# Gate rows on ScalarE, direction products among the last gates, and four unread products at the start

## What was changed

The rows of the gate are made by ScalarE (four instructions for each group, each of 64 columns with the tanh as its scale) and no longer by VectorE in one instruction; the half that was added there is now the bias of the copy that takes the gate out. The direction weights and their product move from banks 6 and 7 early on TensorE to banks 4 and 5 among the last gates. The transposes that spread the second-layer scales move into the last turns of the expert loop, with the VectorE products that use them. GpSimd's clearing of the convolution's padding and its batch-norm terms move later. The orders of TensorE, VectorE and ScalarE up to the expert loop are rewritten, so that all statistics of block 3 stand ahead of the loop. TensorE begins with four products of the identity with itself, 128x512 each, whose result nothing reads.

```diff
# VectorE
-            def gate_rows(gr):
-                gs = group(gr)
-                dve.wait_ge(conv2_tanh, gr + 1)
-                v.scalar_tensor_tensor(out=gspread[:, gs, :], in0=over(g2[:, gs], GP), scalar=1.0,
-                                       in1=rep(half_ident[:, :].rearrange("p (o c) -> p o c", o=1), 1, GP),
-                                       op0=ALU.add, op1=ALU.mult).then_inc(gate_rows_ready, 1)
...
             moe_scale(b, 0)
-                if b == 0:
-                    moe_slots(3, 2, T2)
+                moe_scale(b, 1)
                 if b == NB - 2:
                     bias_columns()
                     shift_columns()
-                moe_scale(b, 1)
-                if b == 0:
-                    moe_aggr(3)
+                    scale_f2()
# ScalarE
+            def gate_rows(gr):
+                act_e.wait_ge(conv2_tanh, gr + 1)
+                for i in range(GP * gr, GP * (gr + 1)):
+                    last = s.activation(gspread[:, i, :], half_ident[:, :], ACT.Copy, scale=g2[:, i:i + 1])
+                last.then_inc(gate_rows_ready, 1)
+
             def gate_out(gr):
                 act_e.wait_ge(gate_in_psum, gr + 1)
-                s.activation(gate[:, group(gr), :].rearrange("p i c -> p (i c)"), bank[gr][:, 0:GP * C], ACT.Copy).then_inc(gate_ready, 1)
+                s.activation(gate[:, group(gr), :].rearrange("p i c -> p (i c)"), bank[gr][:, 0:GP * C], ACT.Identity,
+                             bias=pos_half[:, 0:1]).then_inc(gate_ready, 1)
...
-            evac_x(0)
             gate_relu(1)
             gate_tanh(1)
+            gate_rows(1)
+            evac_x(0)
             gate_out(1)
-            gelu(0, 0)
             tanh(0)
-            evac_x(1)
-            c_copy(0)
             gate_relu(2)
             gate_tanh(2)
+            gate_rows(2)
+            c_copy(0)
             gate_out(2)
+            evac_x(1)
             gate_relu(3)
+            gate_tanh(3)
+            gate_rows(3)
+            gelu(0, 0)
+            gate_out(3)
+            conv_weights_copy()
             tanh(1)
-            gate_tanh(3)
-            gate_out(3)
             evac_x(2)
             c_copy(1)
+            conv_product_copy()
# TensorE
             def wd_out():
                 pe.wait_ge(w_conv, W_CONV)
+                pe.wait_ge(rows_T_copied, 2 * NG - 1)
                 for k in range(4):
-                    last = t.transpose(bank[6][0:C, P * k:P * (k + 1)], wd[:, k, :], ident[:, :])
+                    last = t.transpose(bank[4][0:C, P * k:P * (k + 1)], wd[:, k, :], ident[:, :])
                 last.then_inc(conv_wT, 1)
...
             def conv_product():
                 pe.wait_ge(conv_wTs, 3)
                 for d in range(8):
-                    last = t.matmul(bank[7][:, C * d:C * (d + 1)], wdT[:, d, :, :].rearrange("p o c -> p (o c)"),
+                    last = t.matmul(bank[4][:, C * d:C * (d + 1)], wdT[:, d, :, :].rearrange("p o c -> p (o c)"),
                                     wcT[:, d, :], start=True, stop=True)
                 last.then_inc(conv_v, 1)
...
+            def scale2_out():
+                pe.wait_ge(bn_step, 10)
+                pe.wait_ge(c_copied, NB)
+                for k in range(KP):
+                    last = t.transpose(bank[7][:, P * k:P * (k + 1)], rep(bn2[:, 0, k:k + 1], 1, P), ident[:, :])
+                last.then_inc(s2_spread, 1)
...
+            def warm_clock():
+                pe.wait_ge(consts, 18)
+                four = rep(ident[:, :].rearrange("p (o c) -> p o c", o=1), 1, 4)
+                for n in range(4):
+                    t.matmul(bank[6].rearrange("p (o c) -> p o c", o=4), ident[:, :], four, start=True, stop=True)
+
+            warm_clock()
             pe.wait_ge(consts, 24)
             traces(0)
...
+            third(3)
+            gate_conv2(2)
+            moe_c(0)
+            fourth(3)
+            gate_spread(2)
             moe_x(1)
-            gate_conv1(2)
-            square(3, 3)
-            moe_c(0)
-            gate_conv2(2)
+            gate_conv1(3)
+            wd_out()
+            gate_conv2(3)
+            wc_out()
             moe_logits(1)
-            third(3)
-            gate_spread(2)
-            fourth(3)
-            gate_conv1(3)
+            gate_spread(3)
+            conv_product()
             moe_x(2)
-            gate_conv2(3)
-            gate_spread(3)
             moe_c(1)
             pe.wait_ge(gate_ready, 4)
             moe_first(0, 1)
-            pe.wait_ge(rows_T_copied, 2 * NG)
+            pe.wait_ge(conv_vs, 1)
             for b in range(NB):
...
                     if b + 2 < NB:
                         moe_logits(b + 2)
+                    elif b == NB - 2:
+                        scale2_out()
```

## What the kernel has to compute

```python
# stage 1: gate (cov = covariance of the normalised image, 64x64)
A = cov / normA
ZY = 0.5 * (I3 - A); Y = A @ ZY; Z = ZY
for _ in range(1, 4):
    ZY = 0.5 * (I3 - Z @ Y); Y = Y @ ZY; Z = ZY @ Z
y = mean(0.5 * Y @ (I3 - Z @ Y) * sqrt(normA), axis=-1)
y = sigmoid(conv2(relu(conv1(y))))          # 1x1 pixel: the centre tap
x = x + y * ln_c(x)
# stage 2: 8192 tokens, 8 experts, top 2
t = ln_t(x); out = t
for e in range(8):
    out = out + combine[:, e:e+1] * (gelu(t @ w1[e] + b1[e]) @ w2[e] + b2[e])
x = x + out
# stage 3: shifted copies in 8 directions, Wd for each, then Wc
x = x + concat([shift(ln_c(x), d) @ Wd[d] for d in range(8)]) @ Wc.T + bc
# stage 4: 8 experts of three layers, batch norms folded in, weights by softmax
x = x + ln_t(x) + experts(ln_t(x))
```

## The kernel as it stood

| what | value |
|---|---|
| median of 3 runs | 325.61 us (323.23 to 325.62) |
| the profiled execution, time | 324.87 us |
| the profiled execution, span | 323.0 us |
| mean granted TensorE clock | 0.966 |
| TensorE busy (products) | 280.5 us, 87% of the span |
| VectorE busy | 219.2 us, 68% |
| ScalarE busy | 147.7 us, 46% |
| GpSimd busy | 134.6 us, 42% |
| share of the chain that ended last | PE 57%, DVE 13%, issue 10%, ACT 7%, POOL 7% |

### Its profile

One profiled execution on the slowest core, in us unless ns is written; L12 is line 12 of the kernel. 1 busy time (PEld: TensorE's weight loads), 2 busy tenths in 40 slices (PEclk: granted clock), 3 DMA queues, 4 the chain that ended last, 5 costly groups with the idle time before them and its releaser, 6 DMA issues.

```text
span 323.0 us, 9441 instructions
## 1 busy us (share of the span) xinstructions
PE 280.5 (87%) x3821; PEld 171.4 (53%) x3821; DVE 219.2 (68%) x683; ACT 147.7 (46%) x274; POOL 134.6 (42%) x155
## 2 busy tenths in 40 slices
PE   0599987569679899979989999999989999999994
PEld 0488876456456566546546565644434444444441
DVE  5968787466787897596795997672334555556773
ACT  2537411314456555653743455469854445452000
POOL 7576464771997536000223599972038000000000
PEclk9999997957999999998999999999989999999999
DMA  7233000085876965966900000000000001100111
GB/s 232 72 86 85 4 4 3 4 208 132 190 175 152 210 156 145 227 167 166 204 2 2 2 0 2 4 2 1 0 2 2 32 2 34 34 32 15 42 41 39
DMA packets 17031, 23.53 MB, mean 73 GB/s; under 512 B 8180, under 2 KB 12828, under 8 KB 16988
## 3 DMA queue, kind: packets, MB, share of 16 engines
q1 hardware_dynamic: 16220, 22.67, 28.1%
q10 hardware_dynamic: 768, 0.26, 0.4%
HBM read 20.57 MB, written 2.36 MB: 71 GB/s over the span
## 4 chain that ended last, share of the span: by engine, by line
PE 57%; DVE 13%; issue 10%; ACT 7%; POOL 7%; DMA 2%; ACTq 1%; SPq 0%; DVEq 0%; POOLq 0%
PE pair L1852 9%; PE pair L1837 9%; PE pair L1818 7%; PE pair L1654 5%; PE pair L1582 4%; PE pair L1605 4%; POOL ln_rstd L609 3%; PE pair L1471 3%; ACT pair L1305 3%; PE pair L1481 2%; DMA x<-in_x_dram 2%; PE pair L1448 2%; PE pair L1864 1%; DVE scaled L848 1%; ACTq L1291 1%
## 5 line engine op out<-in xcount | busy, mean ns | idle before, releaser
L1177 DVE SCALAR_TENSOR_TENSOR hid<-pair,neg_shift,ln_x 128x512 f32<-128x512 f32 x64 | 45.1, 746 | 32.0 <-PE pair L1837 32.0
L1305 ACT ACTIVATE pair<-pair,cols 128x512 f32<-128x512 f32 x64 | 39.5, 657 | 26.9 <-PE pair L1582 24.9
L609 POOL TENSOR_TENSOR ln_rstd<-ln_var,neg_half 128x8 f32<-128x8 f32 x16 | 26.4, 1657 | 49.2 <-DVE ln_var L870 49.2
L1582 PE MATMUL pair<-xs,w1f 64*64 64x256 f32 x512 | 35.7, 396 | 0.5 <-ACT gate L1235 0.3
L1852 PE MATMUL pair<-hid,fo 64*64 64x256 f32 x512 | 35.0, 388 | 0.6 <-DVE hid L1177 0.6
L1818 PE MATMUL pair<-xs_ffn,f1f 64*64 64x512 f32 x256 | 33.8, 600 | 1.6 <-ACT hid L1381 1.0
L1605 PE MATMUL pair<-scaled,w 64*64 64x256 f32 x512 | 34.7, 387 | 0.0
L1654 PE MATMUL pair<-xp,vconv 64*64 64x256 f32 x512 | 32.4, 401 | 0.0
L1852 PEld LDWEIGHTS pair<-hid,fo 64*64 64x64 f32 x512 | 19.0, 135 | 20.7 <-issue 11.9
L848 DVE TENSOR_TENSOR scaled<-pair,xs_ffn 128x1024 f32<-128x1024 f32 x16 | 19.5, 1218 | 9.9 <-ACT pair L1305 8.5
L848 DVE TENSOR_TENSOR scaled<-pair,hid 128x1024 f32<-128x1024 f32 x16 | 19.5, 1219 | 9.1 <-ACT pair L1305 6.9
(11 more groups left out here) (225 smaller groups left out, 538.8 us busy)
## 6 DMA issues: line engine op xcount, KB each, us to landing
xs_ffn<-c_dram SPq DMA_DIRECT2D x32, 256.0 KB, 5.5
hid<-c_dram SPq DMA_DIRECT2D x32, 256.0 KB, 6.1
out_dram<-x SPq DMA_DIRECT2D x8, 256.0 KB, 2.1
x<-in_x_dram SPq DMA_DIRECT2D x3, 512.0 KB, 6.7
x<-in_x_dram SPq DMA_DIRECT2D x2, 256.0 KB, 3.0
w1f<-in_L_ffn_w_dram SPq DMA_DIRECT2D x2, 128.0 KB
w<-in_L_ffn_w_dram SPq DMA_DIRECT2D x2, 128.0 KB
f1f<-in_L_ffn_W_dram SPq DMA_DIRECT2D x2, 128.0 KB
```

What stands on the lines that cost most here:

```text
L609: g.tensor_tensor(ln_rstd[:, st, b % 2, :], ln_var[:, st, b % 2, :], neg_half[:, 0:T2], ALU.pow).then_inc(ln_rstd_ready[st], 1)
L1177: v.scalar_tensor_tensor(out=hid2[:, n % 2, u, :].rearrange("p (j n) -> p j n", j=2), in0=h, scalar=neg_shift2[:, k, u:u + 1], in1=w, op0= ...
L1305: s.activation(h, h, ACT.Gelu, bias=cols[:, e:e + 1]).then_inc(hidden_gelu, 1)
L1582: last = t.matmul(pair[N % 2][halves(th), i, 2 * P * u:2 * P * (u + 1)], w1f[halves(i), C * e:C * (e + 1)], xs[halves(i), b % 3, 2 * P * t ...
```

## Timing with the edit

The kernel now needs 1.7% more time.

The changed kernel takes 329.5 us, the median of four runs from 326.56 to 331.28, against 325.62 us before on the same chip (four runs from 323.23 to 329.4). The ratio is 1.0167, with a 95% interval from 1.0102 to 1.0231, so it is slower, by 1.0 to 2.3%. Some executions fall into a slower state, and all ratios leave these out on both sides, so a ratio may differ from that of the medians. The profiled execution has a span of 327.4 us against 323.0, and its mean granted clock of TensorE is 0.925 against 0.966. That is the largest difference between the two pages: TensorE's products are busy for 293.1 us and not 280.5 us, with eight more instructions.

What follows compares the result with a forecast made beforehand. Three engines passing pieces of four groups bound the kernel up to 74 us, then TensorE paces the expert loop. Terms 3 - 1 + 2.4 + 1 + 1.5 - 1.2 = 5.7 us saved gave 320 us, range 315 to 324.

Steps and rivals of the forecast that it cites:

- 3 us of TensorE work at the loop's entry: Loop's entry: of about 4 us TensorE work taken from the full 20 to 40 us stretch, 3 us counted as saved.
- 2.4 us of a wait: Ahead of block 3's transposes: the 2.43 us wait should go, as block 3's statistics now stand ahead of the loop.
- 1 us from the early products: First eight transposes (1.97 us, against 1.32 by the later rate) and products behind them: early products give back about 1 us.
- 1.5 us of clock: From 60 to 71 us, at a granted clock of 0.76: a fuller TensorE stretch may recover 1.5 us.
- 1 us for a longer gate chain: Gate rows on ScalarE: 1.4 us for each group in place of 0.52 us, counted as 1 us lost.
- 1.2 us for the scales in the loop: Expert loop: scale transposes cost some 0.7 us there and their vector work about 0.5 us.
- the longer gate chain on ScalarE, 329 us: Gate chains, not TensorE's fill, set the pace: 0.9 us more for each of four groups; slower by over 1% had 0.08.
- the 1.4 us forecast: Gate rows on ScalarE: sixteen small instructions at 0.35 us, 1.4 us for each group in place of 0.52 us.

Runs made afterwards that it cites:

- the one with both parts undone: Changed kernel with the direction products put back to their old place and without the four unread products at the start: 323.15 us, ratio 1.0004.

## Review

### Why the prediction was wrong

**The main cause.** Most of the last gates, and the direction products that the change put behind them, run at the lower of TensorE's two clock levels. From 44 to 60 us and from 60 to 83 us the granted clock was 0.89 and 0.78 before, and 0.78 and 0.50 after. The direction product takes 3.67 us there and not 2.0, after a wait of 2.0 us, and the expert loop's second product starts 4.9 us later than before, which is, in sum, the loss. With the clock held the loss is gone: with unread products of the identity put into TensorE's waits (fillers, in what follows) the clock in the two stretches was 1.00 and 0.93, and the changed kernel took 318.44 us (315.42 to 320.42) in place of 329.5 (326.56 to 331.28), though TensorE had 6.7 us more to do. Nothing else was altered in it.

**Clock and place together.** The time at the lower level in a stretch is twice its length times what the granted clock lacks to 1: about 14 us before (2 x 16 x 0.11 + 2 x 23 x 0.22) and 30 us after (2 x 16 x 0.22 + 2 x 23 x 0.50). The table has it from one trace of each kernel, with the start of the transposes of the first block's results in that trace. The medians come from four jobs, in which the kernel before took 325.62 to 326.41 us.

| kernel | clock 44 to 60, 60 to 83 us | at the lower level, 44 to 83 us | first block's results | median |
|---|---|---|---|---|
| before | 0.89, 0.78 | 14 us | 92.04 us | 325.62 us |
| changed | 0.78, 0.50 | 30 us | 96.89 us | 329.5 us |
| changed, without the early unread products | 0.79, 0.53 | 28 us | 98.35 us | 328.7 us |
| changed, direction products put back | 0.89, 0.63 | 21 us | 91.04 us | 325.14 us |
| changed, both of these | 0.79, 0.51 | 29 us | 94.71 us | 323.15 us |
| before, with the direction products late | 0.71, 0.50 | 32 us | 101.68 us | 337.4 us |
| before, with fillers | 1.00, 0.85 | 7 us | 92.52 us | 323.02 us |
| changed, with fillers | 1.00, 0.93 | 3 us | 89.02 us | 318.44 us |
| changed, with fillers, direction products put back | 1.00, 0.88 | 6 us | 88.93 us | 321.91 us |
| changed, with fillers, without the early unread products | 1.00, 0.93 | 3 us | 88.16 us | 320.43 us |

The time at the lower level alone doesn't give the time of the kernel: the changed kernel (30 us) and the one with both parts undone (29 us) are 2.2 us apart at the first block's results and 6.4 us in their medians; the rest comes later, where the clocks of the two traces differ again (0.97 and 1.00 from 110 to 166 us). At the low clock the place of the direction products costs 3.6 us at the first block's results (98.35 against 94.71 us, neither with the early products); with the clock held it costs nothing that the traces show (89.02 against 88.93 us). So the loss is that of work at half rate on the way into the loop: the three medians above that of the kernel before belong to the kernels that have both the late place and the low clock.

**The forecast of 320 us.** Its range ended at 324, and 329.5 us lies outside, on the other side of the kernel before. Its sum had a saving of 5.7 us: 3 us of TensorE work at the loop's entry, 2.4 us of a wait, 1 us from the early products and 1.5 us of clock, less 1 us for a longer gate chain and 1.2 us for the scales in the loop. The trace has a loss of 4.9 us at the loop's entry and 4.4 us in the span.

**The step that failed: "a fuller stretch at 60 to 71 us may recover 1.5 us of clock".** The prediction took it that more work for TensorE there would raise its clock of 0.76. The stretch did become fuller, 10.64 in place of 7.34 of 11 us. But the clock fell ahead of it, at 59.8 us, in the second of two waits for VectorE (0.56 and 1.14 us), and was 0.50 until 83.7 us. What was put there ran at half rate: the direction product took 3.67 us and not 2.0, two sets of transposes 1.06 us each and not 0.62 and 0.64, the second block's router products 1.89 us and not 1.06. A busy TensorE was taken for a fast one.

**The second step that failed: "3 us of the 4 at the loop's entry".** The prediction moved 4 us of TensorE work out of the full stretch and counted on idle TensorE time among the last gates to hide most of it. The four microseconds did leave the stretch from 20 to 40 us (TensorE busy 16.91 in place of 19.17 us), and the gates of groups 1 to 3 came 2.2, 2.2 and 1.45 us earlier. But the product needs ScalarE's copies, which stand behind the last gate's own copy, so it waited 2.0 us and ended at 78.0 us, with the loop behind it. There is room: with the products put back TensorE waits 2.49 us at the loop's entry for VectorE's routing weights. At the held clock the late products fit, and at the low clock they didn't. Put late in the kernel before, with the third block's token transposes behind them, they made 337.4 us of 326.41; 3.5 us of these were there, at a lower clock, before any of them had run.

**The rival that was named: the longer gate chain on ScalarE, 329 us.** Its time came true by luck; its reason didn't. Four rows of the gate take 1.06 us on ScalarE, less than the 1.4 us forecast, and the last three gates came earlier. It priced 0.9 us more for each group and nothing for the clock.

**What was right.** The wait of 2.43 us ahead of block 3's transposes is gone, and the changed kernel's lag falls there from 6.5 to 4.0 us; but 1.2 us go behind it, to a new wait for VectorE's routing weights. The kernel before keeps its wait with fillers too (2.74 us); it enters the loop 2.15 us after the changed kernel with fillers and has the first block's results 3.5 us after it. The first eight transposes took 1.09 in place of 1.97 us. But after the four unread products the clock fell again, to 0.61 from 14 to 27 us, and the gate of group 0 came 2.6 us later than before; without those products the changed kernel took 328.7 us, and with fillers but without them 320.43 us, so they neither make nor mend the loss. The scales in the loop, put at 1.2 us, seem to have cost some 0.5 us: the lag is 3.8 us at the sixth block's results and 4.3 us at the last transposes of all.

**The clock, by rule and by rows.** The Trainium skill, on the page "TensorE: Matmul & The Clock Gate", section "What's actually happening", puts it that "the default state is throttled, and activity releases the throttle"; the falls within the waits, and the clock that the fillers held, agree. That the clock stayed at 0.50 while TensorE was busy 20.46 of 23 us (60 to 83 us, changed kernel) doesn't plainly agree. The Trainium skill's section "HAM oscillation — how this bites in real kernels" on the same page counts a penalty of half of the time at the lower level. By that rule, as an estimate, the 27 us less at the lower level with fillers (30 less 3) are worth 13 us; the kernels differ by 11.1 us, with the fillers' own work in it. By the same rule the changed kernel and the one with both parts undone (30 and 29 us) should be level; they differ by 2.2 us at the first block's results, so what runs at the lower level counts too.

**What stays open.** Why the clock among the last gates is lower after the change isn't settled. The waits around the falls are no longer than before (0.82 and 1.33 us, then 0.56 and 1.14 us, against 1.55 us, then 1.58 and 0.91 us before); it is the return that comes late, 23.9 us after the second fall against 10.2 us. Moving the direction products has a part in it in the kernel before: with that one move all four runs had a mean clock from 0.909 to 0.926, and the kernel before on that chip 0.945 to 0.971. In that trace the clocks part where the early places are empty, with a wait of 2.90 in place of 1.41 us and a fall at 40.5 us; whether the later falls follow from it isn't shown. In the changed kernel the move doesn't decide it: with the products put back and no early products the clock was as low, 0.79 and 0.51. Nor were the gate rows and the orders tried one by one.

### What to carry to other kernels

Read the granted clock of the very stretch that work is moved into, and price the work at that level: a stretch with idle TensorE time and a clock of 0.76 is a warning, not room. Work taken out of a full stretch can cost more than it saves where it lands on the way into the next stage at half rate, and a few unread products in TensorE's waits (here 6.7 us of them, for 11.1 us in the changed kernel, and no clear gain in the kernel before) are a cheap test of whether the clock is the price. Do that test before changing orders, since the same change was 1.7% slower without it and 2.8% faster than the kernel before with it.

### What the runs showed of the hardware that was not expected

- TensorE can be busy by the profile and stay at the lower clock: 20.46 of 23 us from 60 to 83 us, and 6.00 of 6 us from 66 to 72 us, at 0.50 throughout, in the changed kernel; with fillers it was busy 20.82 of these 23 us, at 0.93.
- The same kernel differs from run to run by its clock: the changed one took 326.56 us at a mean granted clock of 0.942 and 331.28 us at 0.915. The time goes with the clock over all four of its runs (0.924 and 0.925 at 329.79 and 329.2 us).
- The records give a clock of 1.00 from 8 to 20 us in the kernel before, though its first eight transposes took 1.97 us and the changed kernel's 1.09 us. In that stretch the row can't be relied on, and the durations of like instructions decide.
- Work was hidden at the full clock that was dear at half of it: the late place of the direction products cost nothing at 0.93 (first block's results at 89.02 us, against 88.93 us with the early place), and 3.6 us at 0.53 and 0.51 (98.35 against 94.71 us).
